# A selective scan beside expert pairs: another order of VectorE's six steps per quarter

## The diff under test

VectorE's order in a quarter with scan and pair was: d_bu, first scan, gate, product, second scan, weighing. It becomes: first scan, gate, weighing of the preceding quarter's pair, second scan, d_bu of the next quarter, product. The first d_bu of a pass stands ahead of the first scan, and the weighing of the last pair of the quarters stands behind them. In passes 3 and 4 the last body is taken out of the hardware loop, on every engine.

```diff
@@ at_quarters
             if first < BODIES:
-                with eng.Fori(first, BODIES) as i:
+                with eng.Fori(first, BODIES - 1) as i:
                     for c in range(SLOTS):
                         quarter(i, c)
+                for c in range(SLOTS):
+                    quarter(BODIES - 1, c)
@@ VectorE
                 def quarter(i, c):
                     pair = moe and not (isinstance(i, int) and i == 0)
                     j = (i - 1) * SLOTS + c
-                    if scan:
+                    if not moe:
                         inputs(p, i, c)
-                        if not moe and (i > 0 or c > 0):
+                        if i > 0 or c > 0:
                             beside(i * SLOTS + c - 1)
                         unit(p, i, c, 0)
-                    if pair:
-                        pair_gate(m, j, c % 2)
-                        pair_up(m, j, c % 2)
-                    if scan:
                         unit(p, i, c, 1)
-                    if pair:
-                        pair_weigh(m, j, c, i)
+                    elif not scan:
+                        if pair:
+                            pair_gate(m, j, c % 2)
+                            pair_up(m, j, c % 2)
+                            pair_weigh(m, j, c, i)
+                    else:
+                        if isinstance(i, int) and i == 0 and c == 0:
+                            inputs(p, i, c)
+                        unit(p, i, c, 0)
+                        if pair:
+                            pair_gate(m, j, c % 2)
+                            if not (isinstance(i, int) and i == 1 and c == 0):
+                                pair_weigh(m, j - 1, (c + SLOTS - 1) % SLOTS, i if c > 0 else i - 1)
+                        unit(p, i, c, 1)
+                        if c < SLOTS - 1:
+                            inputs(p, i, c + 1)
+                        elif not (isinstance(i, int) and i == BODIES - 1):
+                            inputs(p, i + 1, 0)
+                        if pair:
+                            pair_up(m, j, c % 2)
...
                 at_quarters(dve, p, quarter, piece)
+                if scan and moe:
+                    pair_weigh(m, PAIRS - LATE - 1, SLOTS - 1, BODIES - 1)
```

## The computation

```python
def step(state, xs):                       # 2048 steps, 512 channels x 16 states
    dt_t, B_t, C_t, u_t = xs
    dA = jnp.exp(dt_t[:, :, None] * A[None])
    state = dA * state + (dt_t * u_t)[:, :, None] * B_t[:, None, :]
    y = jnp.einsum('bdn,bn->bd', state, C_t)
    return (state, y)
...
gu = jnp.einsum('nh,eih->nei', x, gu_w)    # every expert for every token
gate, up = (gu[..., :I], gu[..., I:])
inter = jax.nn.silu(gate) * up
inter_w = inter * W[:, :, None]            # routing weights, zero outside the top 8
out = jnp.einsum('nei,ehi->nh', inter_w, dp_w)
```

## Baseline

| what | value |
|---|---|
| time, median of three runs | 1186.01 us |
| the profiled execution: time / span | 1185.05 us / 1182.9 us |
| busy TensorE / VectorE / GpSimd / ScalarE | 993.1 / 970.1 / 651.9 / 405.7 us |
| VectorE busy, 255 to 960 us: scans / d_bu / product / weighing / gate | 237.1 / 112.7 / 64.8 / 62.2 / 61.7 us |
| mean granted TensorE clock | 0.945 of full speed |
| chain that ended last | VectorE 36%, TensorE 30%, issue 10% |

### One profiled run, no edit

How to read it: one execution, slowest core, us unless ns; L and a number is a source line. 1 busy time by engine, 2 the same in 40 slices (tenths; PEclk the granted TensorE clock), 3 DMA queues, 4 the chain that set the end, 5 groups by cost and what they waited for, 6 DMA issues and landing times.

```text
span 1182.9 us, 10823 instructions
## 1 busy us (share of the span) xinstructions
PE 993.1 (84%) x2394; PEld 434.4 (37%) x2400; DVE 970.1 (82%) x1247; ACT 405.7 (34%) x661; POOL 651.9 (55%) x530
## 2 busy tenths in 40 slices
PE   8656476777988997966988996978899999999997
PEld 5223122433333433532333442533333336444443
DVE  5699999899999989789999989789999986344333
ACT  3544354152433652152533652053333321111111
POOL 0288589366857877256857876349888860000000
PEclk9878799988989998998999998999999999999999
DMA  4111111232444452433534542334555432344342
GB/s 149 55 45 54 35 62 56 55 121 88 127 112 133 129 162 70 128 95 96 136 102 121 150 140 94 94 89 151 147 155 166 150 123 85 125 134 126 122 128 67
DMA packets 84496, 129.44 MB, mean 109 GB/s; under 512 B 11740, under 2 KB 32860, under 8 KB 84324
## 3 DMA queue, kind: packets, MB, share of 16 engines
q1 hardware_dynamic: 84144, 128.41, 36.3%
q10 hardware_dynamic: 308, 0.54, 0.2%
HBM read 126.01 MB, written 2.90 MB: 109 GB/s over the span
## 4 chain that ended last, share of the span: by engine, by line
DVE 36%; PE 30%; issue 10%; ACT 2%; DVEq 1%; ACTq 0%
DVE states L883 10%; PE bank L1183 9%; PE bank L1172 8%; DVE d_bu L868 8%; PE bank L1161 7%; DVE inter L910 4%; DVE bank L900 3%; DVE act L891 3%; DVE tmp_a L813 2%; PE bank L1219 2%; ACT bank L577 1%; PE bank L1132 1%; DVE z_gate L791 1%; DVE dt L849 1%; PE bank L1156 1%
## 5 line engine op out<-in xcount | busy, mean ns | idle before, releaser
L459 POOL TENSOR_TENSOR prod<-states,c_repl 128x512 f32<-128x512 f32 x256 | 352.8, 1384 | 239.2 <-DVE states L883 238.4
L1172 PE MATMUL bank<-h_moe,w_gu 128*128 128x512 f32 x512 | 271.6, 657 | 82.5 <-DVE bank L900 82.3
L883 DVE TENSOR_TENSOR_SCAN states<-bank,carry,d_bu 128x512 f32<-128x512 f32 x248 | 313.3, 1277 | 28.7 <-DVE d_bu L868 14.0
L577 ACT ACTIVATE bank<-dt,a_neg 128x512 f32<-128x512 f32 x256 | 176.0, 690 | 425.8 <-DVE states L883 425.5
L468 POOL TENSOR_TENSOR y<-y,prod 128x512 f32<-128x512 f32 x192 | 252.2, 1314 | 17.3 <-ACT y L641 1.5
L1161 PE MATMUL bank<-h_moe,w_gu 128*128 128x512 f32 x512 | 244.5, 600 | 9.6 <-issue 5.6
L1183 PE MATMUL bank<-inter,w_down 128*128 128x512 f32 (+1 forms) x528 | 248.3, 593 | 1.4 <-DVE inter L910 1.4
L1172 PEld LDWEIGHTS bank<-h_moe,w_gu 128*128 128x128 f32 x512 | 98.2, 202 | 234.8 <-DVE bank L900 135.1
L591 ACT ACTIVATE act<-bank 128x512 f32<-128x512 f32 x132 | 77.1, 584 | 229.6 <-PE bank L1161 206.9
L900 DVE TENSOR_TENSOR bank<-act,bank 128x512 f32<-128x512 f32 x132 | 91.9, 696 | 70.1 <-PE bank L1172 59.9
L1161 PEld LDWEIGHTS bank<-h_moe,w_gu 128*128 128x128 f32 x512 | 95.9, 195 | 142.2 <-issue 123.8
(11 more groups left out here) (130 smaller groups left out, 672.7 us busy)
## 6 DMA issues: line engine op xcount, KB each, us to landing
w_gu<-pair_w SPq DMA_DIRECT2D x132, 256.0 KB, 2.7
w_rep<-w_scratch SPq DMA_DIRECT2D x264, 128.0 KB, 3.0
w_down<-pair_w SPq DMA_DIRECT2D x132, 128.0 KB, 2.5
b_rep<-bc_scratch SPq DMA_DIRECT2D x64, 256.0 KB, 4.0
c_repl<-bc_scratch SPq DMA_DIRECT2D x64, 256.0 KB, 4.4
x_tok<-x_in SPq DMA_DIRECT2D x4, 512.0 KB, 3.4
out_dram<-x_mid SPq DMA_DIRECT2D x4, 512.0 KB, 3.1
w_in<-in_proj SPq DMA_DIRECT2D x1, 1024.0 KB, 6.1
```

The source lines that it names most:

```text
L459: nc.gpsimd.tensor_tensor(prod[:, r, e, :], states[:, hf, d, :], c_repl[:, hf, :], ALU.mult).then_inc(prod_done[hf], 1)
L577: nc.scalar.activation(da_bank(p, i, e)[:], dt[p % 2][:, d, :], ACT.Exp, scale=a_neg[:, d, bass.ds(i * HALVES + c // 2, 1)]).then_inc(da_r ...
L883: v.tensor_tensor_scan(states[:, hf, d, :], da_bank(p, i, e)[:], d_input[:, e, :], carry[:, d, bass.ds(i * HALVES + hf, 1)], ALU.mult, ALU ...
L1172: last = mm(up_ps[:], w_gu[:, s, k * 2 * P + P:(k + 1) * 2 * P], h_moe[:, k, :], start=(k == 0), stop=(k == KH - 1))
```

## Measured

The edit saved 0.68% of the run time.

The kernel became faster by two thirds of a per cent: 1177.45 us median (1174.62 to 1182.8, six runs) against 1185.91 us (1184.1 to 1187.63, six runs), ratio 0.9932 with a 95% interval of 0.9915 to 0.9949. The gain is 8.5 us; 16 us was forecast, and the time lies inside the forecast range.

A forecast was written before the change was run, and what follows sets the result against it. VectorE was taken to set the pace in the three mixed passes; of the 21.2 us ceiling a quarter was written off for stretches with TensorE busy: 21.2 x 0.75 = 16 us, 1186 - 16 = 1170 us, range 1158 to 1183 us.

The forecast's parts named there:

- two dependency gaps: VectorE, mixed passes: scan idles 11.9 us behind d_bu, product 9.3 us behind the gate; the new order separates these neighbours.
- the ceiling: VectorE, 84 quarters of three mixed passes: at most 11.9 + 9.3 = 21.2 us to gain, about 0.25 us per quarter.
- wanted correspondingly later: TensorE in the quarters: product a scan and d_bu later, weighing half a quarter later, but their results are needed later too.
- the feared bunching: Rival: TensorE's three groups per quarter bunch up, VectorE waits net 0.2 us in 84 quarters: 17 us, 1203 us; slower 0.08.
- TensorE and GpSimd have slack: Per quarter, TensorE's up projection idles 0.44 us, GpSimd before its states product 0.56 us; both exceed the 0.33 us given up.

## Afterwards

### Why the prediction was half right

The direction held and the range, 1158 to 1183 us, held the time; the size was off by half, 8.5 us instead of 16 us. The main cause: the new order made VectorE wait for B. Its d_bu, which multiplies by B, stood idle 42.0 us in the mixed passes (the three that both scan and work on pairs) where it had stood 6.1 us. With the new order kept, but ScalarE's copy of B and SyncE's load of B moved ahead in their programs ("B early" below), the kernel took 1147.03 us, 30.4 us less than the changed kernel; the same two moves on the old order gave under 4 us (1182.31 us, ratio 0.9973). The late B thus hid about three quarters of what the new order with an early B gained: 1186 - 1147 = 39 us.

Point by point:

- **That the new order removes two dependency gaps: right.** The scan's idle time behind d_bu fell from 11.9 to 0.2 us, the product's behind the gate from 9.3 to 0.6 us.
- **That 21.2 us, the sum of these gaps, is the ceiling: too low.** The prediction counted the idle gaps alone, 0.33 us in a steady quarter. With B early a steady quarter fell from 5.79 to 5.28 us, 0.51 us: here an instruction that doesn't need its predecessor's output also starts before that one has ended. From d_bu's start to the next start it was 1.45 us ahead of the dependent scan (878.32 to 879.77 in the kernel before) and is 1.11 us ahead of the product (859.01 to 860.12 with B early); from the gate's start, 0.76 us against 0.58 us. The row of d_bu in the kernel before:

```profile
878.32 1.21 DVE L868 TENSOR_TENSOR d_bu<-dtu,bank 128x1024 f32<-128x1024 f32 x1
```

Over 84 quarters 0.51 us is 43 us, an estimate from one steady quarter. From first to last scan the three mixed passes of the kernel with an early B lost 44.6 us (634.7 to 590.1). There the shorter pieces (14 us) and the 6 us of wait at d_bu that went are about offset by 21 us more of the scan's wait for ScalarE's decays (9.4 to 30.6 us).
- **That what TensorE makes from the later product and weighing is wanted correspondingly later: the step that failed.** It holds for the pair's own results: inside the mixed passes the product's wait for TensorE's up projection even fell, from 3.1 to 1.7 us, so the feared bunching did not come. It does not hold for the two things that stand behind TensorE's pair work without being part of the pair: SyncE's loads, where B stands behind weights that up must free, and TensorE's and ScalarE's preparation pieces, where B's copy stands behind a piece that TensorE comes to only after up. They came later while d_bu came earlier. Both late steps take part. Before, TensorE waited 80.8 us in the mixed passes, at up, for the product; after, it waited 24.9 us there and 52.1 us at the gate projection for the weighing, where no wait of note had been. The two halves of the change show which of them made B late: with product and weighing late but d_bu left in its place, the wait at d_bu was 22.3 us and the kernel 1.4% slower than before (1204.4 us); with d_bu early and the rest as before, it was 5.7 us and the kernel 1.3% faster (1168.83 us). The change as a whole is slower than this half of it. Whether the late product or the late weighing costs more stays open: no run moved only one of them.
- **That TensorE and GpSimd have slack: true for the quarters, and only just.** Between 830 and 960 us TensorE's idle time ahead of its pair groups went from 9.9 us to 4.1 us (0.7 + 3.4), GpSimd's before its product with the states from 12.7 to 7.6 us. The kernel after has done its last scan at 950 us; from 830 to 945 us, where both still scan, it is 8.8 to 4.1 us and 10.9 to 7.6 us.

```profile
L461 POOL TENSOR_TENSOR prod<-states,c_repl 128x512 f32<-128x512 f32 x44 | 56.1, 1275 | 7.6 <-DVE states L885 7.0
...
L1190 PE MATMUL bank<-h_moe,w_gu 128*128 128x512 f32 x96 | 45.9, 601 | 0.7 <-DVE bank L902 0.4
L1179 PE MATMUL bank<-h_moe,w_gu 128*128 128x512 f32 x92 | 45.3, 615 | 3.4 <-DVE inter L912 3.4
```

- **The pass ends were not looked at.** Behind the last scan of a pass TensorE is the limit: behind that of pass 3 it was busy 209.1 of 217 us before and 213.2 of 222 us after, with 552 and 560 matmuls. With weighing and product later it owes more groups there when the scans end: the time from the last scan of a pass to the first of the next, or to the end, grew by 1.8, 1.8 and 4.5 us, 8.2 us in all. It grew by 9.5 us with product and weighing late alone, and by 1.1 us with d_bu ahead alone, so it belongs to the late pair work. Leaving the last quarters of a pass in the old order was not tried.
- **A gain that wasn't foreseen: less busy time on VectorE.** It fell by 36 us. Shorter preparation pieces between the quarters, the convolution, z_gate and u, account for 16 us of it: 24 x (1303 - 927) + 12 x (1379 - 1020) + 8 x (1063 - 684) ns. Most of the rest is the overlap named above, for busy time counts a stretch in which two instructions overlap once: a steady quarter was busy 5.45 us before and 5.28 us with B early, an estimated 14 us over 84 quarters. Why the pieces got shorter is argued, not shown: in the new order d_bu and product stand between the second scan and the piece, and GpSimd, which works on the scan's states, is further along or done. With B early, and so without the wait at d_bu, the busy time stayed at 933.7 us; each half of the change alone left it at 957.7 us (d_bu ahead) and 971.5 us (product and weighing late).

An estimate from these terms closes on the 15.7 us that the time from first to last scan of the three mixed passes lost: 43 us of gaps and overlap and 16 us of pieces gained; 36 us of new wait at d_bu and 8 us more of the scan's wait for ScalarE (9.4 to 17.4 us) lost; 43 + 16 - 36 - 8 = 15 us. That this equals the 16 us forecast is chance: the forecast had none of the last three terms, and only half of the first. That the time fell inside the range is luck to that extent too.

### What to carry to other kernels

When an instruction on the engine that sets the pace is moved earlier, follow each of its inputs back to its source through every in-order queue, DMA issue included; move the makers of those inputs by as much, or the gap can come back as a wait for them, as here (42.0 us at d_bu). When another is moved later, list everything that stands behind what it releases, not only what it feeds: buffers freed for loads, and unrelated work that follows it in program order. And time the halves of a reordering singly: here one half alone beat the whole.

### What the hardware showed that was not expected

A dependent neighbour costs VectorE more than the idle gap that the trace shows: 0.34 us from d_bu to the scan that reads it (1.45 against 1.11 us, start to start), of which 0.23 us is shown as idle time. The Trainium skill's page VectorE: DVE Perf Modes, section "The DRAIN you can't avoid", reports that a semaphore after each of eight copies cost nothing extra; it does not say that a copy there waited for the one ahead. Here a neighbour that must wait for its predecessor's output starts 0.34 us (behind d_bu) and 0.18 us (behind the gate) later than one that needn't.

The same convolution piece, three instructions of 128x512 with both inputs in SBUF, took 4.09 us beside GpSimd in the kernel before and 2.32 us behind it in the kernel after, where d_bu had just waited 3.11 us for B. Timeline of the kernel before, and of the kernel after:

```profile
320.90 1.27 POOL L459 TENSOR_TENSOR prod<-states,c_repl 128x512 f32<-128x512 f32 x1
321.23 4.09 DVE L813 SCALAR_TENSOR_TENSOR tmp_a<-u_raw,w_conv,tmp_a 128x512 f32<-128x512 f32 x3
...
322.73 1.26 POOL L468 TENSOR_TENSOR y<-y,prod 128x512 f32<-128x512 f32 x1
```

```profile
316.73 1.27 POOL L470 TENSOR_TENSOR y<-y,prod 128x512 f32<-128x512 f32 x1
...
319.81 2.32 DVE L815 SCALAR_TENSOR_TENSOR tmp_a<-u_raw,w_conv,tmp_a 128x512 f32<-128x512 f32 x3
```

GpSimd's product and sum run across the first; its last one before the second ends ahead of it (318.00 against 319.81 us). The Trainium skill's page SBUF — State Buffer, section "Who interferes with whom", says that a VectorE instruction with two SBUF inputs contends with a GpSimd instruction that reads SBUF, and that the ports they share are an exclusive lock. The longer time of the first row agrees with it; no run here took GpSimd's work away to show it by itself.
